# Twenty-eight products that nobody reads are taken out of a graph layer

## The edit

The helper and its three uses are removed: 8 products behind the identity, 4 and 3 behind the transposes of the two head tiles, and 13 behind the last chunk. The transposes and their waits stay as they are.

```diff
-            def keep_busy(n):
-
-
-                for _ in range(n):
-                    mm.matmul(U[1][:, 0:P], ident[:, :], ident[:, :], start=True, stop=True)
-
             pe.wait_ge(ident_ready, 1)
-            keep_busy(8)
-            for m, busy in enumerate((4, 3)):
+            for m in range(HEAD):
                 pe.wait_ge(stage_in[m], stage_count(m))
                 transpose_piece(m, BLK[0], m).then_inc(T_made, 1)
-                keep_busy(busy)
 
             def first_block():
...
             pe.wait_ge(U_copied, FULL)
             pe.wait_ge(g_loaded, 32)
-            keep_busy(13)
             turn_chosen(0)
             turn_chosen(1)
             multiply_chosen(0)
```

## The program it belongs to

```python
def _laplacian(A):                    # A is 1354 x 1354, x is 1354 x 64
    d = jnp.sum(A, axis=-1)
    dinv = 1.0 / jnp.sqrt(d)
    return A * dinv[:, None] * dinv[None, :]

S = _laplacian(adj)
P = I + t[0] * S + t[1] * (S @ S)     # t = sigmoid(theta)
S = _laplacian(P)
rank = jnp.argsort(jnp.argsort(-S, axis=-1), axis=-1)
S = S * (rank < 4)                    # the four largest of each row stay
out = x + (S @ relu(layernorm(x))) @ W.T + b
```

## The kernel as it stood

| what | value |
|---|---|
| time, median of 3 | 242.97 us (242.89 to 243.93) |
| profiled execution | 243.16 us, span 241.0 us |
| TensorE (PE) busy | 235.2 us, 98% |
| VectorE (DVE) busy | 188.7 us, 78% |
| ScalarE (ACT) busy | 91.7 us, 38% |
| chain that ended last | PE 94%, DMA 2%, DVE 2%, ACT 1% |
| identity products (line 1008) | 56 instructions, 9.2 us busy |

### One profiled run, no edit

One profiled execution on the slowest core, in us unless ns is written; L12 is line 12 of the kernel. 1 busy time (PEld: TensorE's weight loads), 2 busy tenths in 40 slices (PEclk: granted clock), 3 DMA queues, 4 the chain that ended last, 5 costly groups with the idle time before them and its releaser, 6 DMA issues.

```text
span 241.0 us, 3382 instructions
## 1 busy us (share of the span) xinstructions
PE 235.2 (98%) x1188; PEld 199.0 (83%) x1188; DVE 188.7 (78%) x306; ACT 91.7 (38%) x193; POOL 64.6 (27%) x71
## 2 busy tenths in 40 slices
PE   6999999999999999999999999999999999999994
PEld 6888888878898889889889888888988988966793
DVE  1598979999833979979879989979969897958373
ACT  3696894395417026044426225226222412020001
POOL 3000005600022700000000770563266076272400
PEclk9999999999999999999999999999999999999999
DMA  5989805553992842899467103103000000000110
GB/s 184 420 301 316 189 14 133 160 115 99 360 314 71 236 123 89 277 272 303 80 186 171 30 22 73 18 16 74 0 22 22 1 16 16 11 14 8 25 54 3
DMA packets 24546, 29.17 MB, mean 121 GB/s; under 512 B 15543, under 2 KB 19950, under 8 KB 24534
## 3 DMA queue, kind: packets, MB, share of 16 engines
q1 hardware_dynamic: 23142, 27.36, 38.5%
q0 software_dynamic: 1392, 1.66, 2.7%
HBM read 28.29 MB, written 0.71 MB: 120 GB/s over the span
## 4 chain that ended last, share of the span: by engine, by line
PE 94%; DMA 2%; DVE 2%; ACT 1%; issue 0%; SPq 0%
PE U L1000 28%; PE U L1001 27%; PE U L1002 27%; PE U L996 3%; PE U L995 3%; DMA row_stage<-in_adj_dram 2%; PE T L974 1%; PE U L1008 1%; DVE prod L955 1%; PE U L1074 1%; PE U L1120 1%; ACT prod L561 1%; PE U L982 1%; PE U L983 1%; PE U L987 1%; DVE V L958 0%
## 5 line engine op out<-in xcount | busy, mean ns | idle before, releaser
L1000 PE MATMUL U<-A_hi,L_lo 128*128 128x512 f32 (+3 forms) x321 | 118.4, 369 | 0.2 <-ACT prod L561 0.2
L1001 PE MATMUL U<-A_lo,L_hi 128*128 128x512 f32 (+3 forms) x321 | 118.1, 368 | 0.0
L1002 PE MATMUL U<-A_hi,L_hi 128*128 128x512 f32 (+3 forms) x321 | 118.1, 368 | 0.0
L1000 PEld LDWEIGHTS U<-A_hi,L_lo 128*128 128x128 f32 (+1 forms) x321 | 59.2, 185 | 11.2 <-ACT prod L561 0.4
L1001 PEld LDWEIGHTS U<-A_lo,L_hi 128*128 128x128 f32 (+1 forms) x321 | 59.1, 184 | 10.4
L1002 PEld LDWEIGHTS U<-A_hi,L_hi 128*128 128x128 f32 (+1 forms) x321 | 59.0, 184 | 10.4
L456 POOL DMA_INDIRECT scrap<-g_scratch,scrap x20 | 23.1, 1157 | 82.9 <-DVE scrap L900 78.3
L499 ACT ACTIVATE LT<-LT,s 128x128 f32<-128x128 f32 x80 | 24.3, 390 | 35.6 <-DVE LT L717 35.6
L456 POOL DMA_INDIRECT h<-g_scratch,scrap x20 | 23.4, 1172 | 13.3 <-DVE scrap L900 8.4
L561 ACT ACTIVATE prod<-U 128x1354 f32<-128x1354 f32 (+1 forms) x10 | 13.0, 1297 | 33.7 <-PE U L996 21.6
L821 DVE CUSTOM_DVE_ANT_0 prod<-prod,vec_bc 128x1354 f32<-128x1354 f32 (+1 forms) x15 | 23.4, 1559 | 2.0 <-DMA prod<-in_adj_dram 0.9
(11 more groups left out here) (147 smaller groups left out, 190.3 us busy)
## 6 DMA issues: line engine op xcount, KB each, us to landing
prod<-in_adj_dram SPq DMA_DIRECT2D x19, 677.0 KB, 4.9
row_stage<-in_adj_dram SPq DMA_DIRECT2D x32, 160.0 KB, 4.8
vec_bc<-vec_scratch SPq DMA_DIRECT2D x3, 677.0 KB, 4.0
row_stage<-in_adj_dram SPq DMA_DIRECT2D x2, 677.0 KB, 5.2
V<-in_adj_dram SPq DMA_DIRECT2D x2, 677.0 KB
prod<-in_adj_dram SPq DMA_DIRECT2D x2, 338.5 KB
row_stage<-in_adj_dram SPq DMA_DIRECT2D x32, 16.0 KB
V<-in_adj_dram SPq DMA_DIRECT2D x1, 338.5 KB
```

The costliest lines, as they stand in the source:

```text
L1000: mm.matmul(o, lo, A_hi[:, k, c0:c1], start=(k == 0), stop=False)
L1001: mm.matmul(o, hi, A_lo[:, k, c0:c1], start=False, stop=False)
L1002: return mm.matmul(o, hi, A_hi[:, k, c0:c1], start=False, stop=False)
```

## Measured

The kernel now needs 1.2% more time.

The kernel without the 28 products took 246.19 us (median of 4, 245.6 to 247.17) against 243.00 us of the kernel before (4 runs, 242.89 to 243.93): ratio 1.0119, 95% interval 1.0093 to 1.0144. It is 3.19 us slower. The profiled execution took 245.6 us, with a span of 243.5 us and a mean granted clock of 0.989 (the profile's share of full speed at which TensorE may run: 1.00 is full, 0.50 half); the four executions lay at 0.989 (245.6 and 245.69 us) and 0.983 (246.69 and 247.17 us).

A forecast was written before the change was run, and what follows sets the result against it. The prediction took TensorE to bound the kernel, with near zero direct gain. It added 2.0 us for the start and 0.5 us for the end to 242.97 us, giving 245.5 us, range 244.0 to 247.0.

The forecast's parts named there:

- what bounds the kernel: Whole kernel: TensorE sets the end (chain of waits 94% TensorE), so losses on it after about 9.5 us go into the time.
- no gain from the work saved: Both ends: the removed products hold almost nothing up, so leaving them out gains near zero directly.
- work and not time alone raises the clock: Start: TensorE begins at half speed and reaches full speed from about 7.3 us, after some 5.7 us of nearly unbroken work.
- Its rival: Start: early slowness is tied to time since the start; with a harmless late gap, 242.9 us; no separate chance given.
- the term of the start: Start: without idle products, real products from 9.50 us run slow for 3 to 5 us, losing 1.5 to 2.5, say 2.0 us.
- the term of the end: End: TensorE idles 3.6 us; falling to half speed would cost about 1.3 us, given 4 in 10, so 0.5 us.

## Review

### Why the prediction was right in its direction, and wrong in the size of both terms

**Main cause.** The removed products computed nothing, but they kept TensorE at work, and so at its full clock when the real products came. Without them real products that bound the kernel ran at half speed at both ends: a product of 512 columns took 0.63 us at the start where it took 0.40 us before, and at the end the granted clock (the profile's share of full speed, 1.00 full, 0.50 half) stood at 0.50 and the last 18 instructions took 2.47 us and not 1.41 us. With the 15 of the start alone left out the kernel took 244.59 us against 243.02 us (+1.57 us); with the 13 of the end alone left out it took 244.72 us (+1.70 us); with all left out it took 246.19 us against 243.00 us (+3.19 us). The halves add up (1.0063 x 1.0054 = 1.0117, whole 1.0119), so the two places account for the whole loss. Transfers are not the cause of the slow start: the DMA engines moved 424 GB/s at the same time in the kernel before, and 412 GB/s after. The forecast was 245.5 us, within 244.0 to 247.0.

**Right: what bounds the kernel.** The forecast took a loss on TensorE after 9.5 us to go straight into the time. The product that began at 11.46 us before began at 12.76 us after (+1.30 us), and VectorE took the last chunk at 233.19 us against 231.87 us (+1.32 us), some 220 us later. Behind that point the traced end lost another 1.13 us; 1.32 + 1.13 us is the 2.5 us by which the span grew.

**Right: no gain from the work saved.** TensorE's busy time fell from 235.2 to 229.9 us and the time got no shorter. With 15 products at the end in place of 13 the kernel got no slower but slightly faster (243.11 against 243.33 us, ratio 0.9982, 0.997 to 0.9994). One reading in this step was wrong at little cost: the forecast had it that the second transposes weren't waited for by the first real product. ScalarE waited 0.53 us for them before and 0.46 us after, and the real product waits for ScalarE. That product began at 9.24 us and not at 9.50 us, in part because the row tiles landed 0.1 to 0.2 us sooner in that execution.

**Right: work and not time alone raises the clock.** The forecast read it from durations that halve between 1.6 and 8 us. Its figures mix two measures: 280 ns is the stretch of the first four transposes by their number, 120 ns the distance between starts of the second four. By one measure it is 280 against 160 ns, or 230 against 120 ns; the reading stands. Its rival was that the engine is slow only for a time after the start. With the first eight products alone left out, full speed came at about 12 us and not at 7.3 us. The Trainium skill says in "TensorE: Matmul & The Clock Gate", section "What's actually happening", that "the default state is throttled, and activity releases the throttle"; by that rule, the traces agree: four transposes took 1.10 us after a start spent idle, and 0.75 us or less in traces where work before them had raised the clock.

**Mis-sized: the term of the start, 2.0 us forecast, 1.57 us measured.** The forecast had the real products run slow for 3 to 5 us, at a loss of 1.5 to 2.5 us, and took the middle. In the profiled execution the first nine took 3.52 us (9.24 to 12.76 us) and not 1.96 us, 1.56 us more; they began 0.26 us sooner, which leaves 1.30 us. The term rested on TensorE needing about 5.7 us of work, the number of one trace. There is no such fixed number. Counted from the first instruction to the start at which the distance between starts first shrinks, the traces show 6.0 us before, about 3 us in another execution of the same start, about 6 us without the first eight, about 7 us without all fifteen, and about 9.5 us (5.82 to about 15.3 us) in another execution without all fifteen. The last two do the same work at the same moments to within 0.04 us, and their products at 12.8 us take 0.41 and 0.63 us. The Trainium skill, in "TensorE: Matmul & The Clock Gate", section "What's actually happening", says that the number of slow products changes from run to run of one kernel; these two traces, of kernels with the same start, agree. The forecast also missed that the clock can be lost again at the start: with only the 4 + 3 products behind the transposes left out, three products took 0.85 us from 9.00 us, and the granted clock fell to 0.50 at about 10.1 us and stayed there until about 13.5 us. That kernel took 245.56 us; in its profiled execution 1.39 us of the loss came from the start, and 1.03 us from a second fall at the end, in spite of the 13 products there.

**Mis-sized: the term of the end, 0.5 us forecast, 1.70 us measured.** The forecast put a fall at 1.3 us, times 4 in 10 that it comes. The chance was the main failure: in all five executions without the 13 alone the mean clock was 0.982 to 0.989, and in all four without the 28 it was 0.983 to 0.989, so it fell every time. The size was too small by 0.4 us. In the two traces the pause of 3.67 us (3.6 us forecast) was over and the first seven late transposes had run at full speed when the granted clock fell, 1.2 to 1.4 us into renewed work; the last 18 instructions then took 2.47 and 2.54 us and not 1.41 us, and the end as a whole 1.1 us more. But those are among the executions with the highest mean clocks. By an estimate from the mean clocks, which comes out at the traced moment in both, the three slowest executions without the 13 fell 7.8 to 8.7 us ahead of their end, and not 5.3 us: in the pause, so that the transposes ran at half speed too. Those took 1.7 to 1.9 us more than the kernel before.

**How the end depends on the number of idle products.** The start is the same in these four kernels, and "fell" means a mean clock of 0.993 or less. The times come from two sets of executions: the row of 0 compares with 243.02 us, the rows of 6 and 15 with 243.33 us.

| idle products at the end | pause ahead of the late transposes | executions that fell | time |
|---|---|---|---|
| 0 | 3.67 us | 5 of 5 | 244.72 us |
| 6 | 2.24 us | 8 of 10 | 244.06 us |
| 13 | 0.68 us | 3 of 18, 9 of 19 | 243.02, 243.33 us |
| 15 | 0.23 us | 0 of 10 | 243.11 us |

So the kernel before already paid for this in some of its executions. That its falls came at the end isn't traced; it is read from their absence with 15 products there and the same start.

**Luck in the sum.** The start was 0.43 us too high and the end 1.20 us too low. The two misses partly cancel, and so 2.5 us stood against 3.19 us measured.

**Open.** Why the clock rises 2.5 us later in one execution than in another with the same work isn't shown by any trace here. Nor is it shown why single executions were over 1 us slow at a mean clock of 1.000 (244.3 us for the kernel before, 244.49 us with 6 products at the end); a late rise at the start, which the mean clock doesn't count, would do it. Only profiled executions have a trace, so for the others the moment of a fall is an estimate from the mean clock.

### What to carry to other kernels

Before taking "useless" products out of TensorE's stream, compare the time of one instruction form at the start, in the dense part and at the end; where it doubles, the products may hold the clock. Here they paid where TensorE was the bound right afterwards, and most where they left almost no pause ahead of the real work. They got in its way where they ran at half speed themselves: with only the first eight left out, the other seven put the first real product off from 9.50 to 10.47 us, and the kernel took 244.65 us, no less than with all fifteen gone. Treat the moment at which the clock rises or falls as a spread and not as a constant: time several executions, with their mean clock beside them.

### What the runs showed of the hardware that wasn't expected

- The granted clock fell after short pauses too: after 0.61, 0.78 and 0.19 us between bursts at the start, and in some executions after 0.68 us at the end that followed 3.06 us of idle products. In every fall that was traced, TensorE was working when it came; in slower executions without the 13, an estimate from the mean clock places it in the pause.
- Once it had fallen at the start, in the midst of unbroken products, it took from about 10.1 to about 13.5 us to come back.
- The profile's clock column shows a fall, but not that the engine is slow when it starts: it reads 1.00 where a product of 512 columns takes 632 ns, and 0.50 where it takes 0.63 us after a fall. The mean clock of an execution counts a fall, at the start too, but not how long the engine was slow before its first rise: with the 15 left out there, six of eight executions had 0.998 to 0.999 and were 1.3 to 1.9 us slower than the median of before.
